# First layer of a four-layer graph network: the weighted sum moved into the next group's projections

### What is the reference?

```python
def _L0_gnn_ref(neuron_states, adjacency, Wq, Wk, Wv):
    q = jnp.einsum('bnd,ed->bne', neuron_states, Wq)
    k = jnp.einsum('bnd,ed->bne', neuron_states, Wk)
    v = jnp.einsum('bnd,ed->bne', neuron_states, Wv)
    rel = jnp.einsum('bnd,bmd->bnm', q, k)
    rel = adjacency.T[None, :, :] * rel
    rel = rel / jnp.linalg.norm(rel, axis=2, keepdims=True)
    return jnp.einsum('bnm,bmd->bnd', rel, v)
...
    h = jnp.maximum(_layernorm(x, axis=-1), 0.0)
    x = x + _L0_gnn_ref(h, adj, L0_gnn_Wq, L0_gnn_Wk, L0_gnn_Wv)
    h = jnp.maximum(_layernorm(x, axis=-1), 0.0)
    x = x + _L1_gnn_ref(h, adj, ...)
    ...
```

### What was edited?

TensorE's order in a step becomes: high projection of group g, weighted sum of the first two graphs of group g-1, low projection of g, turn of g+1, weighted sum of the other two graphs of g-1, relations of g, both halves of v0 of g, norms of g. In the first group the turn of group 1 comes behind the norms. VectorE's output of group g-1 moves into step g, ahead of the masked relations; its statistics of the group after next move behind them, and in the first group behind the parts of h of group 1. ScalarE normalises two groups ahead, at the end of a step, and group 1 ahead of the first step. The small setup vectors and the setup product of the adjacency move from the first step to steps 2 and 3; the copies of the later layers' weights, from behind step 0 to behind step 2. After the last step the weighted sums of group 15 and its output follow by themselves.

```diff
@@ -271,33 +271,38 @@
             pe.wait_ge(su_dve, 1)
 
 
-            def l0(g, first):
+            def l0(g, setup=None):
+
+                first = isinstance(g, int) and g == 0
                 pe.wait_ge(hi_ready, g + 1)
                 proj_t(0, m_hi, m_lo, "hi")
+                if not first:
+                    apply_rel(g - 1, 0)
                 pe.wait_ge(lo_ready, g + 1)
                 proj_t(0, m_hi, m_lo, "lo").then_inc(S("g_done"), 1)
-                if first:
-                    pe.wait_ge(su_dve, 2)
-                else:
-                    pe.wait_ge(S("fin0"), g)
-                v0(0)
+                if not first:
+                    turn(g + 1, 5)
+                    apply_rel(g - 1, 1)
+                if setup:
+                    setup()
                 pe.wait_ge(S("gt_ready"), g + 1)
                 for b in range(GB):
                     for c in range(C):
                         m = pe.matmul(ps[:, 4, nodes(b)], h_t[:, c, nodes(b)], buf_a[:, c, nodes(b)],
                                       start=(c == 0), stop=(c == C - 1))
                 m.then_inc(S("rel_done"), 1)
+                if first:
+                    pe.wait_ge(su_dve, 2)
+                else:
+                    pe.wait_ge(S("fin0"), g)
+                v0(0)
                 v0(1)
-                turn(g + 1, 5)
-                pe.wait_ge(S("rel_lo_ready"), g + 1)
-                pe.wait_ge(S("v_lo_ready"), 2 * g + 1)
-                apply_rel(0)
                 pe.wait_ge(S("rel2_ready"), g + 1)
                 for k in range(GB):
                     m = pe.matmul(ps[:, 7, k:k + 1], rel2[:, nodes(k)], ones[:, 0:1], start=True, stop=True)
                 m.then_inc(S("nrm_done"), 1)
-                pe.wait_ge(S("v_lo_ready"), 2 * g + 2)
-                apply_rel(1).then_inc(S("out0_done"), 1)
+                if first:
+                    turn(1, 5)
 
             def v0(half):
 
@@ -305,24 +310,34 @@
                     m = proj_n(half_bank(2, b), (h_hi, h_lo), nodes(b), v0_hi, v0_lo)
                 m.then_inc(S("v_done"), 1)
 
-            def apply_rel(half):
+            def apply_rel(g, half):
+                if half == 0:
+                    pe.wait_ge(S("rel_lo_ready"), g + 1)
+                pe.wait_ge(S("v_lo_ready"), 2 * g + half + 1)
                 for b in (2 * half, 2 * half + 1):
                     cols = slice(b * D, (b + 1) * D)
                     for i, (r, v) in enumerate(((rel_hi, v_hi), (rel_hi, v_lo), (rel_lo, v_hi))):
                         m = pe.matmul(half_bank(2, b), r[:, nodes(b)], v[:, cols], start=(i == 0), stop=(i == 2),
                                       skip_group_check=True)
-                return m
-
-            l0(0, True)
-
-            pe.wait_ge(S("nrm_ready"), 1)
-            pe.wait_ge(su_dve, 3)
-            pe.transpose(ps[:, 7, 0:N], adj_s[:], ident[:])
-            for c in range(C):
-                m = pe.matmul(ps[:, 7, D:2 * D], bv_rep[:, c, :], w_o[:, c, :], start=(c == 0), stop=(c == C - 1))
-            m.then_inc(su_pe, 1)
-            with pe.Fori(1, G) as g:
-                l0(g, False)
+                if half:
+                    m.then_inc(S("out0_done"), 1)
+
+            def turn_adj():
+
+                pe.wait_ge(S("nrm_ready"), 3)
+                pe.wait_ge(su_dve, 3)
+                pe.transpose(ps[:, 7, 0:N], adj_s[:], ident[:])
+                for c in range(C):
+                    m = pe.matmul(ps[:, 7, D:2 * D], bv_rep[:, c, :], w_o[:, c, :], start=(c == 0), stop=(c == C - 1))
+                m.then_inc(su_pe, 1)
+
+            for g in range(3):
+                l0(g)
+            l0(3, turn_adj)
+            with pe.Fori(4, G) as g:
+                l0(g)
+            apply_rel(G - 1, 0)
+            apply_rel(G - 1, 1)
 
 
             def project_f(bank, f, w_hi, w_lo, name):
@@ -604,19 +619,20 @@
             lo_part(0)
             split(v0_hi[:], v0_lo[:], ps[:, 2:4, 0:D]).then_inc(su_dve, 1)
             stats(1, 1, x_in, 32)
...
+            def setup_vectors():
...
             def setup_adj():
 
@@ -630,23 +646,9 @@
                 dve.tensor_tensor(v_lo[:, cols], ps[:, 2 + half, :], f32(v_hi[:, cols]), ALU.subtract)\
                    .then_inc(S("v_lo_ready"), 1)
 
-            def l0(g, stats_args, between=None):
-                if stats_args:
-                    stats(g + 2, *stats_args)
-                v_lo_part(g, 0)
-                dve.wait_ge(S("rel_done"), g + 1)
-                dve.tensor_tensor(rel[:].rearrange("p (b n) -> p b n", b=GB),
-                                  ps[:, 4, :].rearrange("p (b n) -> p b n", b=GB),
-                                  bc(adj_n[:], GB), ALU.mult).then_inc(S("rel_ready"), 1)
-                dve.wait_ge(S("rel_hi_ready"), g + 1)
-                dve.tensor_tensor(rel_lo, rel[:], f32(rel_hi), ALU.subtract).then_inc(S("rel_lo_ready"), 1)
+            def out0(g):
+
                 v_lo_part(g, 1)
-                hi_part(g + 1)
-                dve.wait_ge(S("nrm_done"), g + 1)
-                dve.tensor_copy(nrm[:], ps[:, 7, 0:GB]).then_inc(S("nrm_ready"), 1)
-                lo_part(g + 1)
-                if between:
-                    between()
                 dve.wait_ge(S("out0_done"), g + 1)
                 dve.wait_ge(S("rnrm_ready"), g + 1)
                 for b in range(GB):
@@ -654,11 +656,40 @@
                                                  rnrm[:, b:b + 1], xg(g, b, 1), ALU.mult, ALU.add)
                 i.then_inc(S("fin0"), 1)
 
-            l0(0, (2, x_in, 48), setup_adj)
-            with dve.Fori(1, G - 2) as g:
+            def l0(g, stats_args, between=None):
+                if not (isinstance(g, int) and g == 0):
+                    out0(g - 1)
+                if between:
+                    between()
+                dve.wait_ge(S("rel_done"), g + 1)
+                dve.tensor_tensor(rel[:].rearrange("p (b n) -> p b n", b=GB),
+                                  ps[:, 4, :].rearrange("p (b n) -> p b n", b=GB),
+                                  bc(adj_n[:], GB), ALU.mult).then_inc(S("rel_ready"), 1)
+                if not (isinstance(g, int) and g == 0):
+                    stats(g + 2, *stats_args)
+                    dve.wait_ge(S("v_done"), 2 * g + 2)
+                    hi_part(g + 1)
+                v_lo_part(g, 0)
+                dve.wait_ge(S("rel_hi_ready"), g + 1)
+                dve.tensor_tensor(rel_lo, rel[:], f32(rel_hi), ALU.subtract).then_inc(S("rel_lo_ready"), 1)
+                if not (isinstance(g, int) and g == 0):
+                    lo_part(g + 1)
+                dve.wait_ge(S("nrm_done"), g + 1)
+                dve.tensor_copy(nrm[:], ps[:, 7, 0:GB]).then_inc(S("nrm_ready"), 1)
+                if isinstance(g, int) and g == 0:
+                    hi_part(1)
+                    lo_part(1)
+                    stats(2, *stats_args)
+
+            l0(0, (2, x_in, 48))
+            l0(1, (3, x_in, 64))
+            l0(2, (4, x_in, 80), setup_vectors)
+            l0(3, (5, x_in, 96), setup_adj)
+            with dve.Fori(4, G - 2) as g:
                 l0(g, (g + 2, x_in, g * 16 + 48))
             l0(G - 2, (0, S("fin0"), 1))
             l0(G - 1, (1, S("fin0"), 2))
+            out0(G - 1)
 
 
             for c in range(C):
@@ -893,28 +924,36 @@
                    .then_inc(S("v_hi_ready"), 1)
 
             def l0(g, nxt):
-                first = isinstance(g, int) and g == 0
-                if not first:
-                    normalise(g + 1, nxt)
+
                 act.wait_ge(S("g_done"), g + 1)
                 act.activation(buf_a[:], ps[:, 0:2, :], ACT.Copy).then_inc(S("gt_ready"), 1)
-                if first:
-                    normalise(g + 1, nxt)
-                v_hi_part(g, 0)
+                if not (isinstance(g, int) and g == 0):
+                    act.wait_ge(S("rel_done"), g + 1)
+                    h_part(g + 1, 5)
                 act.wait_ge(S("rel_ready"), g + 1)
                 act.activation(rel_hi, rel[:], ACT.Copy).then_inc(S("rel_hi_ready"), 1)
-                v_hi_part(g, 1)
                 act.activation(rel2[:], rel[:], ACT.Square).then_inc(S("rel2_ready"), 1)
-                h_part(g + 1, 5)
-
-            l0(0, 1)
+                v_hi_part(g, 0)
+                if isinstance(g, int) and g == 0:
+                    v_hi_part(0, 1)
+                    h_part(1, 5)
+                if nxt is not None:
+                    normalise(g + 2, nxt)
+                if not (isinstance(g, int) and g == 0):
+                    v_hi_part(g, 1)
+
+            normalise(1, 1)
+            l0(0, 2)
+            l0(1, 3)
+            l0(2, 4)
             act.wait_ge(w_in2, 16 * len(loads2))
             for i, (hi, lo) in enumerate(staged):
                 act.activation(flat(hi[:]), wstage[:, i], ACT.Copy)
             act.activation(o1_hi[:], w_o[:], ACT.Copy).then_inc(su_hi, 1)
-            with act.Fori(1, G - 1) as g:
```

(23 more changed lines are left out.)

### What did one profiled run look like?

The page is one execution under the profiler, slowest core; times in us unless marked ns, Lnnn a source line. Parts: engine busy times, 40 slices in busy tenths (PEclk is TensorE's granted clock), DMA queues, the critical chain, the costliest instruction groups (busy, mean ns, idle before and its releaser), DMA issues.

```text
span 816.9 us, 18855 instructions
## 1 busy us (share of the span) xinstructions
PE 719.8 (88%) x6545; PEld 641.3 (79%) x6545; DVE 671.3 (82%) x1309; ACT 529.0 (65%) x870; POOL 505.1 (62%) x480
## 2 busy tenths in 40 slices
PE   5999999999689999999999999998788788767997
PEld 4888888888478888888888888887766677656997
DVE  4667667666768999999999999999399999968884
ACT  2745554554267777777777777787477778754662
POOL 1632323232278888889988888888255555546983
PEclk9999999999779999999999999999899999999999
DMA  7440000000000000000000000000000000001333
GB/s 223 154 148 32 0 0 0 0 0 0 2 1 2 1 0 0 0 0 0 0 0 0 0 0 0 0 0 0 1 1 0 0 0 0 0 1 53 123 108 128
DMA packets 20915, 19.97 MB, mean 24 GB/s; under 512 B 1696, under 2 KB 20768, under 8 KB 20896
## 3 DMA queue, kind: packets, MB, share of 16 engines
q1 hardware_dynamic: 20896, 19.73, 7.3%
HBM read 11.34 MB, written 8.39 MB: 24 GB/s over the span
## 4 chain that ended last, share of the span: by engine, by line
PE 47%; issue 22%; DVE 16%; ACT 6%; POOL 6%; DMA 2%; SPq 1%; DVEq 0%; POOLq 0%; ACTq 0%
PE ps L241 14%; PE ps L333 12%; PE ps L373 6%; PE ps L362 5%; DVE h_lo L691 4%; PE ps L465 3%; PE ps L523 3%; POOL rstd L1105 2%; DVE xs L791 2%; PE ps L386 2%; DVE st L567 2%; ACT h_t L880 2%; ACT h_hi L884 2%; PE ps L256 2%; DMA xs<-in_x_dram 2%
## 5 line engine op out<-in xcount | busy, mean ns | idle before, releaser
L1149 POOL TENSOR_TENSOR pr<-wstage,mx 128x1024 f32<-128x1024 f32 x64 | 120.9, 1900 | 42.6 <-DVE mx L686 42.6
L1156 POOL TENSOR_TENSOR pr<-pr,rinv 128x1024 f32<-128x1024 f32 x64 | 120.1, 1899 | 7.2 <-DVE rinv L702 7.2
L874 ACT ACTIVATE xn<-xs,nmr,rstd 128x256 f32 (+1 forms) x192 | 99.2, 590 | 7.0 <-POOL nmr L1108 7.0
L678 DVE TENSOR_TENSOR wstage<-ps,maskb 128x1024 f32<-128x1024 f32 x64 | 76.2, 1212 | 23.2 <-PE ps L362 23.2
L567 DVE BATCH_NORM_STATS2 st<-xs 128x6 f32 (+1 forms) x256 | 89.4, 411 | 4.8 <-DMA xs<-in_x_dram 4.1
L1100 POOL TENSOR_TENSOR veps<-mv,eps_c 128x4 f32<-128x4 f32 x64 | 25.6, 400 | 105.8 <-DVE mv L574 105.8
L927 ACT ACTIVATE pr<-pr 128x1024 f32<-128x1024 f32 x64 | 67.7, 1060 | 20.6 <-POOL pr L1149 20.5
L922 ACT ACTIVATE pr_t<-ps 128x512 f32<-128x512 f32 x128 | 69.5, 597 | 16.4 <-PE ps L373 16.4
L686 DVE TENSOR_REDUCE mx<-wstage 128x8 f32<-128x1024 f32 x64 | 76.2, 1211 | 0.6
L695 DVE TENSOR_REDUCE sums<-pr 128x8 f32<-128x1024 f32 x64 | 75.1, 1194 | 0.0
L373 PE MATMUL ps<-ident,pr 128*128 128x128 f32 x512 | 69.9, 280 | 3.5 <-POOL pr L1156 1.9
(11 more groups left out here) (154 smaller groups left out, 2048.0 us busy)
## 6 DMA issues: line engine op xcount, KB each, us to landing
xs<-in_x_dram SPq DMA_DIRECT2D x16, 512.0 KB, 3.4
out_dram<-xs SPq DMA_DIRECT2D x15, 512.0 KB, 3.0
out_dram<-xs SPq DMA_DIRECT2D x2, 256.0 KB, 2.2
wq<-in_L_gnn_Wq_dram SPq DMA_DIRECT2D x1, 256.0 KB, 3.6
wk<-in_L_gnn_Wk_dram SPq DMA_DIRECT2D x1, 256.0 KB, 3.9
wv<-in_L_gnn_Wv_dram SPq DMA_DIRECT2D x1, 256.0 KB, 3.9
w_o<-in_L_gnn_Wo_dram SPq DMA_DIRECT2D x1, 256.0 KB, 5.5
wstage<-in_L_gnn_Wq_dram SPq DMA_DIRECT2D x1, 256.0 KB, 5.7
```

The source lines that it names most:

```text
L678: dve.tensor_tensor(sc[:, b2], ps[:, 0:R, b2 * C * N:(b2 + 1) * C * N].rearrange("p r (f n) -> p r f n", f=C), maskb[:].unsqueeze(1).unsqu ...
L874: i = act.activation(xn[:, b, :], xg(g, b, 1), ACT.Identity, bias=nmr[:, 0, b:b + 1], scale=rstd[:, 0, b:b + 1])
L1149: pool.tensor_tensor(pr[:, half, b2].rearrange("p r f n -> p (r f) n"), sc[:, b2].rearrange("p r f n -> p (r f) n"), bcol(mx[:, b2, :], N) ...
L1156: pool.tensor_tensor(t, t, bcol(rinv[:, 2 * half + b2, :], N), ALU.mult).then_inc(S("prob_ready"), 1)
```

### What were the times without the change?

| what | value |
|---|---|
| time, median of 3 runs | 817.18 us (817.05 to 818.64) |
| profiled execution: its own time; its span | 818.7 us; 816.9 us |
| busy share of the span: PE, DVE, ACT, POOL | 88%, 82%, 65%, 62% |
| first projection of groups 0, 1, 2 starts at | 14.98, 30.32, 41.37 us |
| first projection of the last two groups starts at | 182.48, 194.21 us |
| the step from 100.18 to 111.95 us | 11.77 us, PE busy 11.15 |
| PE starts in that step: proj_t, v0(0), relations, v0(1), turn, apply_rel(0), norms, apply_rel(1) | 100.18, 103.77, 105.31, 107.02, 108.53, 109.52, 110.34, 111.15 us |

### What did the forecast say?

TensorE was taken to bound the first layer's steady steps, the new order closing a loop of 11.5 us. Terms -3 + 2.8 + 3.2 + 1.4 + 1.7 + 2.6 gave about +9: 826 us, range 819 to 832.

### Faster or slower?

New time over old: 1.0068, so slower.

The changed kernel takes 824.13 us (median of 7 runs, 820.86 to 824.95), the kernel before beside it 817.79 us: the ratio is 1.0068, with a 95% interval of 1.0051 to 1.0085. The change makes the kernel slower by 6.3 us. The profiled executions have spans of 821.8 and 816.9 us.

A forecast was written before the change was run, and what follows sets the result against it.

The forecast's parts named there:

- The steady step: First layer, each repeated step: TensorE's 0.62 us wait hidden, a loop of 11.5 us closed; about 3 us off over 14 steps.
- The way in which it might have been faster: First layer: loop at TensorE's own 11.15 us a step, start delays mostly absorbed, about 814 us; faster had chance 0.13.
- First step: Layer one's start: normalise of group 1 ahead of ScalarE's copy moves the relations to about 24.6 us; +2.8 us.
- Second step: First layer, second turn: waits for group 2's late statistics, GpSimd's root and the normalise; about +3.2 us.
- Setup work: First layer: setup vectors in step 2 hold up the masking, about +1.4 us; weight copies behind it delay ScalarE's copy, +1.7.
- End of the layer: First layer's end: norms' copy behind VectorE's low part, then GpSimd's power and the output with TensorE idle; about +2.6 us.

### Why the prediction came out right, and where its sizes were off

The main cause of the slower kernel is the first five steps of the first layer (a step works one group of four graphs). They took 74.4 us instead of 61.7, while the ten steady steps, 5 to 14, gained 0.67 us each. With the first normalise put back behind the copy, the second statistics taken earlier and the setup work back in the first step, the new order took 810.3 us, 0.989 (0.9873 to 0.9906) of the time of the kernel before. The normalise alone gave back 5.65 us of the steps, the statistics 1.96 on top of it, and the setup work alone 6.03. The forecast, about 9 us slower, named this cause and these steps; 6.3 us was measured.

- **The steady step.** The forecast was that the new order hides TensorE's 0.62 us wait but closes a loop (output, values, cast, projections, turn and weighted sums) of an estimated 11.5 us, so 0.2 us comes off. The loop is there: with 0.46 us more on VectorE ahead of the output, the step grew by 0.45. But it is 11.08 us long, and 0.67 comes off: this is the term that was mis-sized, some 3 us forecast where 6.7 came over ten steps. Most of the miss lies in two groups: from start to start the low projection takes 0.93 us and was put at 1.1, the turn takes 0.79 and was put at 1.0. Both were put near the durations of their rows (1.09 and 1.04 us), and the modelled ends of rows overlap the next group. These two make 0.38 of the 0.42 us between 11.5 and 11.08; the values, the high projection, the weighted sums and the hand-overs were each within 0.1 us of the forecast.
- **The way in which it might have been faster.** It was that the loop holds at TensorE's own 11.15 us, with the delays at the start mostly absorbed. The delays weren't absorbed. The step did come that low, though not as TensorE's own work, since a longer output lengthened it at once. TensorE's rows are busy 11.00 of 11.08 us here, but they hide waiting: the values start 2.03 us behind the start of the relations and the next projection 0.95 us behind that of the norms, where in the kernel before what followed these two groups started 1.71 and 0.81 us behind. By these distances TensorE waits an estimated 0.46 us in each step. The Trainium skill, Perfetto Trace Analysis, Identifying the Most-Contended Engine, says that matmul busy time is not a good measure of how close a kernel is to its peak, because pipelined instructions look smaller in a trace. This trace agrees that it misleads, though the other way: here the rows look larger than the work.
- **First step, forecast +2.8 us, measured +4.42.** The mechanism was right: ScalarE's normalise of group 1 ahead of the copy delays the relations, to 23.47 us where 24.6 was forecast. With the normalise behind the copy the step was 5.65 us shorter. What was missed is the granted clock: after 4.61 us without work TensorE ran the relations at 1.2 GHz, 3.78 us instead of 1.95. Matmuls put into the idle time gave back 2.15 us without moving the wait. The Trainium skill, TensorE: Matmul & The Clock Gate, "What's actually happening", says that throttled is the default state and activity releases it; the rows agree, 0.50 behind the idle time and 1.00 when it is filled.
- **Second step, forecast +3.2, measured +3.43.** The wait of the second turn for late statistics was the reason given, and it is only a part: with the statistics early 1.96 us came back. The rest is TensorE at the lower clock, which the forecast hadn't: the step's high projection then still took 3.53 us, against 1.97 in a steady step.
- **Setup work, forecast +1.4 in the third step and +1.7 behind it; measured +1.41, then +2.69 and +0.78.** With it back in the first step these steps took 10.99, 11.76 and 11.39 us, no longer than before. The fifth step wasn't forecast. GpSimd's low parts of the weights, until 75.5 us, stand ahead of its root for the next group, and the turn there waits 0.84 us for the normalise.
- **End of the layer, forecast +2.6, measured +2.26: a near size by another path.** The forecast let GpSimd's power and then the output run with TensorE idle. But the power took 1.01 us and not 1.98 and was done at 213.97 us, and the output waited until 215.22 for the last weighted sums. These had waited 1.20 and 0.67 us for VectorE's low parts, and from 212 to 216 us the granted clock was 0.55. So the near size is in part luck, and it isn't steady: the same end took 16.81 us at a granted clock of 1.00 in the kernel with the setup work back, and 17.50 at 0.87 here, against 15.24 before.

The sum: the first five steps +12.7, the ten steady steps -6.7, the end +2.3, together +8.3 in the first layer from the first projection on, which started 0.7 us earlier here. The rest of the kernel, unchanged, took 2.7 us less in this pair of traces, and that leaves the 4.9 us between the two spans; the medians are 6.3 apart. That the total came out near is in part luck: a loss of the start that was forecast 3.6 us too small and a steady gain forecast 3.7 us too small cancelled.

### What carries over to other kernels?

A pipeline deeper by a stage has to be filled. Follow the first steps by themselves, on every engine in its own order of instructions, because one early normalise on an engine that serves the critical copy cost nearly as much here (5.65 us) as the ten steady steps gained (6.7). Size a loop by the distances from start to start of the matmul groups, taken where the next group has nothing to wait for, and not by their durations. To see whether a busy engine is the limit, lengthen another link of the loop by a known amount: if the step grows by that amount, the loop through that link is a limit. Whether the engine has slack beside it is another question, which the start-to-start distances help to answer.

### What did the runs show of the hardware that was not expected?

GpSimd's small operations took longer when they started within some of VectorE's operations. In the kernel before, the power of the norms took 1.98 us, started while VectorE formed h_lo from two tiles in SBUF:

```profile
111.52 1.23 DVE L583 TENSOR_TENSOR h_lo<-h_t,h_hi 128x1024 fp32r<-128x1024 f32 x1
111.64 1.98 POOL L1133 TENSOR_TENSOR rnrm<-nrm,expo 128x4 f32<-128x4 f32 x1 [4.33 <-DVE nrm L646]
```

In the changed kernel it starts behind h_lo and takes 1.01 us. The product nmr took 1.02 us in the changed kernel's third step, where it started within an h_lo, and 0.20 in a steady step, where it started within a_hi, which has one of its two inputs in PSUM (ps):

```profile
62.77 1.22 DVE L598 TENSOR_TENSOR h_lo<-h_t,h_hi 128x1024 fp32r<-128x1024 f32 x1
63.03 1.02 POOL L1147 TENSOR_TENSOR nmr<-neg_mean,rstd 128x4 f32<-128x4 f32 x1
...
110.75 0.68 DVE L646 TENSOR_TENSOR a_hi<-ps,a_hi 128x512 fp32r<-128x512 f32 x1
...
111.05 0.20 POOL L1147 TENSOR_TENSOR nmr<-neg_mean,rstd 128x4 f32<-128x4 f32 x1
```

The Trainium skill, GPSIMD Engine Reference, Key points, says that GpSimd shares its SBUF interfaces with VectorE and contends with its instructions in a 2-port performance mode or with two SBUF inputs. On two SBUF inputs these durations agree: the surplus of 0.97 and 0.82 us is near the time that h_lo still had to run, 1.11 and 0.96 us. The cast of h, which has one input, lengthened an operation too, neg_mean from 0.23 us in a steady step to 0.75; in which mode the cast ran, no row shows:

```profile
47.78 0.69 DVE L594 CAST h_hi<-h_t 128x1024 fp32r<-128x1024 f32 x1 [0.21 <-PE ps L241]
47.81 0.75 POOL L1140 TENSOR_SCALAR neg_mean<-mv 128x4 f32<-128x4 f32 x1
```

No run tested it by itself.
